# The last causal attention of a four-batch hybrid network: keys on partitions, values stationary on four column groups

## What was changed

Scores are now computed twice. In the search, queries are on partitions and the causal mask is added by a bf16 matmul of an identity and a mask tile; VectorE takes the least (scores are negated) of both heads in one reduction. GpSimd splits the minima into three bf16 parts and TensorE turns them into rows. In the weighing, keys are on partitions; a three-row matmul adds the negated minima and ScalarE takes the exponential straight from PSUM for both heads into a float32 tile. The values, with a column of ones for the row sum, are stationary as 128 x 32 float32 blocks, and the four heads of a group write to four 32-partition stripes of one PSUM bank. Per group of 4 heads and 512 queries the output is copied, transposed and divided. The two kinds of step alternate in a fixed list (12 searches first) over three PSUM slots of two banks each. Stores to DRAM follow the parts as they are made, all stacks of a batch stay in SBUF, and the subtractions that make the parts go from GpSimd to VectorE.

```diff
+B_SEARCH = [(Q, g, a, i, c) for Q in range(4) for g in range(2) for i in range(4 * g, 4 * g + 4) for c in range(g + 1)
+            for a in range(2)]
+B_WEIGH = [(Q, g, j, a) for Q in range(4) for g in range(2) for j in range(4 * g + 4) for a in range(2)]
+B_STEPS = [(Q, g, j) for Q in range(4) for g in range(2) for j in range(4 * g + 4)]
+
+
+def b_order():
+
+    n = 0
+    for u in range(96):
+        yield "search", u
+        if 12 <= u < 28 and u % 2 == 1 or u >= 30:
+            yield "weigh", n
+            n += 1
+    while n < 96:
+        yield "weigh", n
+        n += 1
+
+
+B_ORDER = list(b_order())
...
+def search_width(i, c):
+
+    return min(512, (i + 1) * P - 512 * c)
+
+
+def weigh_span(g, j):
+
+    first = max(512 * g, P * j)
+    return first, 512 * (g + 1) - first
+
+
+def wait_slot(eng, sm, m):
+
+    if m >= 3:
+        kind, n = B_ORDER[m - 3]
+        eng.wait_ge(sm["searched" if kind == "search" else "exp"], n + 1)
...
+    def search(slot, Q, a, i, c):
+        w = search_width(i, c)
+        for h in range(2):
             rows = slice(64 * h, 64 * h + 48)
-            return nc.tensor.matmul(out[:, 0:w], k.q_stack[rows, parity, i * P:(i + 1) * P],
-                                    k.k_stack[rows, parity, c0:c0 + w], start=True, stop=True)
-
-        def value(p, i, j, h, part, last):
-            start = j == 0 and part == 0
-            if h in B_SPLIT:
-                return nc.tensor.matmul(k.ps[:, 6 + i % 2, h * P:(h + 1) * P], k.probT[:, part, h, j * P:(j + 1) * P],
-                                        k.v_heads[:, bass.ds(p * 24 + j * 192, P)], start=start, stop=last)
-            return nc.tensor.matmul(k.ps[:, 6 + i % 2, h * P:(h + 1) * P], k.probT_whole[:, j * P:(j + 1) * P],
-                                    k.v_whole[:, bass.ds(p * 24 + j * 192, P)], start=start, stop=last)
-
-        pe.wait_ge(sm[("even_stacks", "odd_stacks")[parity]], turn * 32 + 32)
-        pe_items(nc, k, pe, sm, p, B_SPLIT, score, 1, value, 4, prev=prev, drain=drain)
-
-    attend_stream(pe, pair)
-    pe.wait_ge(sm["o_norm"], 66)
+            mm = nc.tensor.matmul(k.ps[:, 2 * slot + h, 0:w], k.q_stack[rows, 2 * Q + a, i * P:(i + 1) * P],
+                                  k.k_stack[rows, 2 * Q + a, 512 * c:512 * c + w], start=True, stop=c != i // 4)
+        if c == i // 4:
+            for h in range(2):
+                mm = nc.tensor.matmul(k.ps[:, 2 * slot + h, w - P:w], k.ident_bf[:], k.mask_q[:], start=False, stop=True)
+        mm.then_inc(sm["search_ps"], 1)
+
+    def weigh(slot, Q, g, j, a):
+        first, w = weigh_span(g, j)
+        for h in range(2):
+            rows = slice(64 * h, 64 * h + 48)
+            nc.tensor.matmul(k.ps[:, 2 * slot + h, 0:w], k.k_stack[rows, 2 * Q + a, j * P:(j + 1) * P],
+                             k.q_stack[rows, 2 * Q + a, first:first + w], start=True, stop=False)
+        for h in range(2):
+            rows = slice(64 * h + 32 * a, 64 * h + 32 * a + 3)
+            mm = nc.tensor.matmul(k.ps[:, 2 * slot + h, 0:w], k.neg_ones[rows, :],
+                                  k.nmT[rows, g, first - 512 * g:512], start=False, stop=j < 4 * g)
+        if j >= 4 * g:
+            for h in range(2):
+                mm = nc.tensor.matmul(k.ps[:, 2 * slot + h, 0:P], k.ident_bf[:], k.mask_k[:], start=False, stop=True)
+        mm.then_inc(sm["weigh_ps"], 1)
+
+    def maxima_to_rows(group):
+        pe.wait_ge(sm["aux"], group + 1)
+        if bank7_reader:
+            pe.wait_ge(sm[bank7_reader[-1][0]], bank7_reader[-1][1])
+        bank7_reader.append(("nmT", group + 1))
+        for i in range(4):
+            mm = nc.tensor.matmul(k.ps[:, 7, i * P:(i + 1) * P], k.aux[:, group % 2, i, :], k.ident_bf[:], start=True,
+                                  stop=True)
+        mm.then_inc(sm["nmT_ps"], 1)
+
+    def values(s):
+        Q, g, j = B_STEPS[s]
+        first, w = weigh_span(g, j)
+        pe.wait_ge(sm["exp"], 2 * s + 2)
+        if j == 0 and s > 0:
+            pe.wait_ge(sm["o"], 2 * Q + g)
+        for a in range(2):
+            for h in range(2):
+                r = 2 * a + h
+                mm = nc.tensor.matmul(k.ps[32 * r:32 * r + 32, 6, 512 - w:512], k.v_aug[:, j, 4 * Q + r, :],
+                                      k.expT[:, (2 * s + a) % 4, h, 0:w], start=j == 0, stop=j == 4 * g + 3)
+        mm.then_inc(sm["value_ps"], 1)
...
+    def outputs_to_tokens(group):
+        pe.wait_ge(sm["o"], group + 1)
+        pe.wait_ge(sm[bank7_reader[-1][0]], bank7_reader[-1][1])
+        bank7_reader.append(("normal", group + 1))
+        for i in range(4):
+            mm = nc.tensor.transpose(k.ps[:, 7, i * P:(i + 1) * P], k.o_rows[:, group % 2, i * P:(i + 1) * P], k.ident[:])
+        mm.then_inc(sm["oT_ps"], 1)
...
+    pe.wait_ge(sm["stack0"], 16 * 4)
+    for m, (kind, n) in enumerate(B_ORDER):
+        wait_slot(pe, sm, m)
+        if kind == "search":
+            Q, g, a, i, c = B_SEARCH[n]
+            if n == 24:
+                pe.wait_ge(sm["stack1"], 16 * 4)
+            search(m % 3, Q, a, i, c)
+        else:
+            Q, g, j, a = B_WEIGH[n]
+            if j == 0 and a == 0:
+                pe.wait_ge(sm["nmT"], 2 * Q + g + 1)
+            weigh(m % 3, Q, g, j, a)
+            if a == 1 and n >= 3:
+                values(n // 2 - 1)
+            if a == 1 and n >= 5 and b_group_done(n // 2 - 2) is not None:
+                outputs_to_tokens(b_group_done(n // 2 - 2))
+        if b_aux_after(m) is not None:
+            maxima_to_rows(b_aux_after(m))
+    values(47)
+    outputs_to_tokens(7)
...
+    def take_output(group):
+        act.wait_ge(sm["value_ps"], (4, 12)[group % 2] + 12 * (group // 2))
+        if group >= 2:
+            act.wait_ge(sm["oT_ps"], group - 1)
+        nc.scalar.activation(k.o_rows[:, group % 2, :], k.ps[:, 6, :], ACT.Copy).then_inc(sm["o"], 1)
+
+    for m, (kind, n) in enumerate(B_ORDER):
+        if kind == "weigh":
+            Q, g, j, a = B_WEIGH[n]
+            w = weigh_span(g, j)[1]
+            act.wait_ge(sm["weigh_ps"], n + 1)
+            if n >= 4:
+                act.wait_ge(sm["value_ps"], n // 2 - 1)
+            nc.scalar.activation(k.expT[:, n % 4, :, 0:w], k.ps[:, 2 * (m % 3):2 * (m % 3) + 2, 0:w], ACT.Exp, scale=-1.0)\
+                .then_inc(sm["exp"], 1)
+            if a == 1 and n >= 3 and b_group_done(n // 2 - 1) is not None:
+                take_output(b_group_done(n // 2 - 1))
+        if b_aux_after(m) is not None:
+            group = b_aux_after(m)
+            act.wait_ge(sm["nmT_ps"], group + 1)
+            if group >= 2:
+                act.wait_ge(sm["weigh_ps"], (8, 24)[group % 2] + 24 * (group // 2 - 1))
+            nc.scalar.activation(k.nmT[:, group % 2, :], k.ps[:, 7, :], ACT.Copy).then_inc(sm["nmT"], 1)
...
+        dve.wait_ge(sm["hi"], w + 1)
+        nc.vector.tensor_tensor(k.rot[:, w, :], k.rot[:, w, :], k.parts[:, w, 0, :], ALU.subtract).then_inc(sm["rest"], 1)
+    for w in range(2):
+        dve.wait_ge(sm["mid"], w + 1)
+        nc.vector.tensor_tensor(k.parts[:, w, 2, :], k.rot[:, w, :], k.parts[:, w, 1, :], ALU.subtract)\
+            .then_inc(sm["lo"], 1)
...
+    def normalize(group):
+        Q, g = group // 2, group % 2
+        dve.wait_ge(sm["oT_ps"], group + 1)
+        rows = k.ps[:, 7, :].rearrange("p (i h d) -> p i h d", i=4, d=32)
+        nc.vector.reciprocal(k.inv_b, rows[:, :, :, 8]).then_inc(sm["inverse"], 1)
+        dve.wait_ge(sm["inverse"], group + 1)
+        nc.vector.tensor_tensor(k.out_b[:, 4 * g:4 * g + 4, 32 * Q:32 * Q + 32].rearrange("p i (h d) -> p i h d", d=8),
+                                rows[:, :, :, 0:8], k.inv_b.unsqueeze(3).to_broadcast([P, 4, 4, 8]), ALU.mult)\
+            .then_inc(sm["normal"], 1)
+
+    for m, (kind, n) in enumerate(B_ORDER):
+        if kind == "search":
+            Q, g, a, i, c = B_SEARCH[n]
+            dve.wait_ge(sm["search_ps"], n + 1)
+            if 2 * Q + g >= 2:
+                dve.wait_ge(sm["aux"], 2 * Q + g - 1)
+            nc.vector.tensor_reduce(k.least[:, g, a, i % 4, c, :],
+                                    k.ps[:, 2 * (m % 3):2 * (m % 3) + 2, 0:search_width(i, c)], AX_X, ALU.min)\
+                .then_inc(sm["searched"], 1)
+            if n % 24 == 23:
+                dve.wait_ge(sm["searched"], n + 1)
+                nc.vector.tensor_tensor(k.least_row, k.least[:, 1, :, :, 0, :], k.least[:, 1, :, :, 1, :], ALU.min)\
+                    .then_inc(sm["least"], 1)
+        elif n % 2 == 1 and n >= 5 and b_group_done(n // 2 - 2) is not None:
+            normalize(b_group_done(n // 2 - 2))
+    normalize(7)
...
+    for part, ready in enumerate(("hi", "mid", "lo")):
+        for w, (stack, kinds) in enumerate(((k.q_dram, Q_PARTS), (k.k_dram, K_PARTS))):
+            sp.wait_ge(sm[ready], w + 1)
+            for r in range(6):
+                if kinds[r] == part:
```

(172 more changed lines are left out.)

## What the kernel has to compute

```python
def _L1_attn_b_ref(x, W_attn, b_attn, W_proj, b_proj):
    B, T, C = x.shape                      # 4, 1024, 128
    H = N_HEAD                             # 16
    hd = C // H                            # 8
    q, k, v = jnp.split(x @ W_attn + b_attn, 3, axis=2)
    # each reshaped to B, H, T, hd
    q = _rope_as_in_source(q)
    k = _rope_as_in_source(k)
    att = jnp.einsum('bhqd,bhkd->bhqk', q, k) * (1.0 / math.sqrt(hd))
    att = jnp.where(causal[None, None, :, :], att, -jnp.inf)
    att = jax.nn.softmax(att, axis=-1)
    y = jnp.einsum('bhqk,bhkd->bhqd', att, v)
    return y.transpose(0, 2, 1, 3).reshape(B, T, C) @ W_proj + b_proj
...
x = x + _L1_attn_b_ref(_layernorm(x, axis=-1), L1_attn_b_W_attn, L1_attn_b_b_attn, L1_attn_b_W_proj, L1_attn_b_b_proj)
```

## The kernel as it stood

| what | us |
|---|---|
| median of three runs | 4534.46 (4532.42 to 4535.65) |
| profiled execution, its own time | 4538.02 |
| its span in the trace | 4536.3 |
| TensorE busy (share of span) | 3271.1 (72%) |
| VectorE busy | 2877.0 (63%) |
| ScalarE busy | 2138.8 (47%) |
| GpSimd busy | 1054.3 (23%) |
| mean granted TensorE clock | 0.864 |

### Profiler output for the unedited kernel

The page is one execution under the profiler, slowest core; times in us unless marked ns, Lnnn a source line. Parts: engine busy times, 40 slices in busy tenths (PEclk is TensorE's granted clock), DMA queues, the critical chain, the costliest instruction groups (busy, mean ns, idle before and its releaser), DMA issues.

```text
span 4536.3 us, 72607 instructions
## 1 busy us (share of the span) xinstructions
PE 3271.1 (72%) x22592; PEld 2256.6 (50%) x22592; DVE 2877.0 (63%) x6815; ACT 2138.8 (47%) x4475; POOL 1054.3 (23%) x1125
## 2 busy tenths in 40 slices
PE   3887887888788464766464669756796559955697
PEld 2666666566566363333351248523583237722476
DVE  3776776777677424555226957577575966659575
ACT  2665665665566022111123348542683328733385
POOL 3111110110111433001543610044100630027100
PEclk9999999999899686887686789878897779977899
DMA  4000000000000110000110010000100000000100
GB/s 147 1 1 2 1 1 2 1 0 1 2 0 1 31 53 25 0 0 3 45 53 7 0 42 24 6 0 0 52 14 6 0 30 27 10 5 0 42 19 10
DMA packets 63940, 75.29 MB, mean 17 GB/s; under 512 B 9469, under 2 KB 42028, under 8 KB 63680
## 3 DMA queue, kind: packets, MB, share of 16 engines
q1 hardware_dynamic: 54208, 54.86, 3.8%
q0 software_dynamic: 9472, 17.35, 1.5%
HBM read 43.31 MB, written 31.98 MB: 17 GB/s over the span
## 4 chain that ended last, share of the span: by engine, by line
PE 48%; issue 19%; DVE 15%; ACT 6%; POOL 6%; another core or an unknown queue 2%; SPq 1%; DMA 1%; DVEq 1%; ACTq 0%; POOLq 0%
PE ps L186 8%; PE ps L323 4%; PE ps L307 4%; PE ps L1216 4%; DVE arena L234 3%; DVE arena L242 3%; PE ps L1016 3%; POOL arena L1162 3%; PE ps L291 3%; PE ps L813 2%; PE ps L919 2%; ACT arena L213 2%; PE ps L1214 2%; ACT arena L219 2%
## 5 line engine op out<-in xcount | busy, mean ns | idle before, releaser
L219 ACT ACTIVATE arena<-arena 128x128 f32<-128x128 f32 (+7 forms) x1024 | 791.4, 773 | 255.9 <-DVE arena L234 248.7
L234 DVE CUSTOM_DVE_ANT_0 arena<-ps,causal 128x128 f32<-128x128 f32 (+7 forms) x1024 | 750.6, 751 | 204.2 <-PE ps L1208 82.2
L213 ACT ACTIVATE arena<-ps 128x512 f16<-128x512 f32 (+7 forms) x1536 | 691.9, 485 | 307.5 <-PE ps L186 302.9
L242 DVE SCALAR_TENSOR_TENSOR arena<-ps,arena 128x512 f16<-128x512 f32 (+3 forms) x1152 | 605.2, 553 | 344.7 <-ACT arena L213 338.1
L186 PE MATMUL ps<-ident,arena 128*128 128x128 f32 x4608 | 727.5, 285 | 90.3 <-DVE arena L242 75.8
L186 PEld LDWEIGHTS ps<-ident,arena 128*128 128x128 f32 x4608 | 504.5, 143 | 282.5 <-issue 113.2
L263 POOL TENSOR_TENSOR arena<-arena 128x16 f32 (+2 forms) x512 | 158.1, 309 | 1916.3 <-DVE arena L253 1693.7
L1162 POOL TENSOR_TENSOR arena<-arena 128x1024 f32<-128x1024 f32 x128 | 421.9, 3320 | 319.2 <-ACT arena L1083 189.4
L323 PE MATMUL ps<-arena 128*128 128x192 bf16 (+1 forms) x4608 | 424.2, 237 | 66.5 <-DVE arena L242 66.1
L1135 DVE TENSOR_TENSOR_SCAN arena<-arena 128x1024 f32<-128x1024 f32 x128 | 413.7, 3268 | 32.4 <-POOL arena L1162 32.1
L323 PEld LDWEIGHTS ps<-arena 128*128 128x128 f16 x4608 | 340.5, 98 | 121.4 <-DVE arena L242 68.5
(11 more groups left out here) (216 smaller groups left out, 4898.0 us busy)
## 6 DMA issues: line engine op xcount, KB each, us to landing
arena<-q_dram SPq DMA_DIRECT2D x32, 256.0 KB, 2.7
arena<-k_dram SPq DMA_DIRECT2D x32, 256.0 KB, 2.9
q_dram<-arena SPq DMA_DIRECT2D x24, 256.0 KB, 3.4
k_dram<-arena SPq DMA_DIRECT2D x24, 256.0 KB, 3.9
arena<-slots_in SPq DMA_DIRECT2D x8, 640.0 KB, 4.7
slots_out<-arena SPq DMA_DIRECT2D x8, 640.0 KB, 4.0
slots_in<-arena POOLq DMA_DIRECT2D x4, 640.0 KB, 8.3
W<-in_m_W_dram SPq DMA_DIRECT2D x1, 2048.0 KB, 9.9
```

The source lines that it names most:

```text
L213: nc.scalar.activation(dst[:, b0 * P:(b0 + nb) * P], k.ps[:, PT_BANKS[m % 2], 0:nb * P], ACT.Copy, scale=P_SCALE if h in split else 1.0).t ...
L219: nc.scalar.activation(k.prob[:, h, 0:w], k.masked[:, h, 0:w], ACT.Exp, bias=k.neg_max[:, h:h + 1], scale=-1.0, accum_out=k.row_sum[:, s:s ...
L234: nc.vector.tensor_tensor_reduce(k.masked[:, h, 0:w], k.ps[:, 2 * h:2 * h + 2, :].rearrange("p a b -> p (a b)")[:, 0:w], k.causal[:, 1024 ...
L242: nc.vector.scalar_tensor_tensor(k.probT[:, 1, h, b0 * P:(b0 + nb) * P], k.ps[:, PT_BANKS[m % 2], 0:nb * P], P_SCALE, k.probT[:, 0, h, b0 ...
```

## Measured

The kernel now needs 1.4% more time.

| | before | after |
|---|---|---|
| median, us | 4534.81 (8 runs) | 4596.94 (4583.5 to 4614.39, 7 runs) |
| ratio to before | | 1.0139, 95% interval 1.0123 to 1.0155 |
| profiled execution, its own time | 4538.02 | 4608.77 |
| its span | 4536.3 | 4607.0 |
| mean granted TensorE clock | 0.864 | 0.786 |

A forecast was written before the change was run, and what follows sets the result against it. TensorE was taken to bound: scores 66, masks and shape changes 25, transposes 8, values 81, sum 180, plus 10 gives 190 us per loop against 213; with setup savings, four batches save 116, so 4418, stated 4410 us; range 4230 to 4590.

The forecast's parts named there:

- TensorE decides: Attention loop: TensorE sets the time; VectorE at about 91 us and ScalarE at 87 us do not bound.
- The sum: TensorE per attention loop: scores 66, masks and shape changes 25, transposes 8, values 81, together 180, plus 10: 190 us.
- the three passes over the scores: Attention loop on TensorE: search, weigh and subtract the maxima, 22 us each for 36,864 paired columns, 66 us.
- the time of five: Value products: a head's two float32 passes follow in order, so five units of eight are needed despite overlapping column groups.
- the 81 of the forecast: Value products per loop: 130 us one after another, 32 at true overlap of four column groups, 81 us expected.
- The strongest way to the other side: Value products: column groups do not overlap, 239 us per loop, 26 more, end at 4615 us; chance of slower 0.20.
- The setup: Before each loop: storing parts as made and subtracting on VectorE shorten TensorE's 22.35 us wait, saving 6 us per batch.

## Review

### Why the prediction was wrong

The main cause of the measured outcome is TensorE's granted clock. The rewritten attention loop does less and would be faster, but in the profiled execution three of its four passes, one per batch, ran at the 1.2 GHz level nearly throughout (mean clock 0.55, 240 us each), where the loop before ran at 2.4 GHz (0.98, 215 us). The clock stayed down because the matmuls use few rows of the array. The one that subtracts the maxima uses 3. Letting that one matmul use 32 rows, 29 of them zeros in the streamed operand, with nothing else changed, raised the mean clock from 0.55 to 0.86 and took the kernel from 4596.94 to 4406.48 us, 2.8% faster than before.

Point by point:

- The prediction held that TensorE decides and that VectorE, with 91 us per loop, and ScalarE, with 87, do not. That was right. VectorE was busy 95 us and ScalarE 88 us per loop, and both wait for TensorE.
- The sum took every TensorE duration from a stretch at full clock and kept them: 0.45 us for a float32 pass of 512 columns, 0.54 us for one tile's scores of two heads. This step failed: 190 us per loop and 4410 us in all were forecast, and three of the four loops took 240. A kernel that changes the shapes of the matmuls may change the clock, and the clock bears on every term that TensorE sets. Eight value passes took 1.00 us at 2.4 GHz and 1.87 us at 1.2 GHz within the same loop. In the kernel before, transposes and products used all 128 rows, and the clock rose 7.7 us after the first scores.
- A line was misread as well. The scores that took 0.54 us, from 4296.61 to 4297.15, were counted as 896 columns per head. They are those of the eighth and last query tile, 1024 columns: the seventh tile's come before them, and the next pair of heads starts after them with 128 columns.

```profile
4292.41 0.55 PE L1208 MATMUL ps<-arena 48*128 48x512 bf16 x4
...
4301.07 0.23 PE L1208 MATMUL ps<-arena 48*128 48x128 bf16 x2
```

- With 1024 columns the three passes over the scores come to 58 us by that line, not 66. This error is small and goes the other way from the outcome.
- The values of a step are eight passes, two for each of four heads. The prediction let them take the time of five, because the two passes of a head must follow each other. That was wrong too, and also to the other side: the eight took 1.00 us, a little over two passes of 0.45 us. At 2.4 GHz the value products of a loop (36 steps of 512 columns) then cost some 36 us, not the 81 of the forecast.
- Had the clock held, the forecast would have been too slow. In its last loop the kernel after did 525 of its 1289 matmuls in 64.7 us at 2.4 GHz; at that rate the whole loop would take some 160 us (an estimate), 30 less than forecast.
- The strongest way to the other side was named as column groups that do not overlap, ending at 4615 us. The measured time is near that number for another reason: they overlap almost wholly.
- The setup was to save 6 us per batch. From the first projection to the first score it went from 33.5 to 28.7 us in the last batch, about 5. TensorE's wait for the stacks of queries and keys shrank from 22.35 to 17.89 us.

The sums meet. Four loops cost 82.6 us more (942.1 against 859.5) and four setups 20.5 us less; all other stretches together grew by about 9 us. That makes 71 us, which is the difference of the two spans (4607.0 and 4536.3).

Was it the clock, or is the clock only a sign of something else? A matmul of 512 columns on 128 rows was added ahead of every search and weighing step, its product overwritten. With that extra work the kernel took 4538.77 us, 58 us less than without it; in its profiled execution (4516.18 us) the loops ran at 0.98 and took 213 us. The same 512 columns on 3 rows left TensorE as busy (98% of the loop, against 94%) and the clock at 0.50 to 0.55; the loops took 329 to 348 us and the kernel 5024.56 us (one run). So it isn't idle time of TensorE, nor the PSUM slots, which all these forms use alike. The loop's own work at a higher clock is seen with the subtraction on 64 rows, which also spares changes of the array's division: a clock of 0.89 to 0.93, 168 to 171 us per loop and 4355.16 us in all, 4.0% below the kernel before.

Two things stay open. How the 51 us between the 32-row and the 64-row form divide between a higher clock and fewer changes of the array's division wasn't separated. And only the subtraction was widened; whether the 48-row scores or the 32-column values hold the clock down as well was not tried. In the form with 32 rows the clock is still low at the start of a loop: 0.53 over the first 53 of 183.5 us of the last one.

### What to carry to other kernels

A rewrite that removes work from TensorE should be priced at both levels of its clock, and the first thing to read in the profile after is the granted clock of the stage, beside the busy share: 97% busy at 0.50 is half speed. Rows of zeros in a thin matmul cost no columns; here widening the thinnest matmul from 3 rows to 32 took 190 us off. If a loop has fewer matmuls, hardly idles, is still slow and shows a low granted clock, look for the matmuls that fill least of the array before looking for waits.

### What the runs showed of the hardware

- In these runs the clock followed the rows that the matmuls used, not the busy time: with a 512-column matmul added to every step it was 0.98 when that matmul used 128 rows and 0.50 to 0.55 when it used 3, with TensorE busy at least 94% and 98% of the loop. Widening another matmul from 3 to 32 rows, most of them zeros in the streamed operand, took it from 0.55 to 0.86.
- TensorE at 1.2 GHz while busy: from 4485.1 to 4546.5 us of the kernel after it was busy 60.26 of 61.40 us at a clock of 0.50, and the clock did not rise in that stretch.
- The same instructions can land at either level: three loops of the kernel after took 240.4 to 240.5 us each at 0.55, the fourth 220.7 us at 0.65. Its seven times spread over 31 us (4583.5 to 4614.39), and three further executions took 4608.77, 4625.19 and 4641.11; those of the kernel before spread over 5 us.
- Four column groups of 32 overlapped almost wholly in float32: eight passes of 512 columns in 1.00 us, where one takes 0.45 us.
- At 2.4 GHz 512 columns of two heads side by side took 0.32 us until the next group when the division of the array changed in between, and 0.22 to 0.23 us when it did not.
